# Layer-norm mean and scale on GpSimd, four batches at a time

**Profile.** One profiled execution on the slowest core, in us unless ns is written; L12 is line 12 of the kernel. 1 busy time (PEld: TensorE's weight loads), 2 busy tenths in 40 slices (PEclk: granted clock), 3 DMA queues, 4 the chain that ended last, 5 costly groups with the idle time before them and its releaser, 6 DMA issues. The chain is left out here.

```text
span 1246.2 us, 37568 instructions
## 1 busy us (share of the span) xinstructions
PE 1083.9 (87%) x12736; PEld 779.0 (63%) x12799; DVE 986.4 (79%) x2441; ACT 698.1 (56%) x1452; POOL 635.1 (51%) x1111
## 2 busy tenths in 40 slices
PE   3579999999999996938888888888885999999998
PEld 3558787787878775625555555555553566666665
DVE  7968888889888885747888878888883777777775
ACT  5446776767677673524454444445442665656664
POOL 3615554545455554353555555555564555555554
PEclk8779999999999998868888988899896999999999
DMA  9120000000000000000000000000000000000000
GB/s 255 25 75 7 8 4 6 5 4 6 4 6 4 6 1 2 1 4 8 6 6 4 6 4 6 4 6 6 4 1 1 2 10 11 9 8 8 8 9 9
DMA packets 26146, 17.53 MB, mean 14 GB/s; under 512 B 6966, under 2 KB 22636, under 8 KB 26092
## 3 DMA queue, kind: packets, MB, share of 16 engines
q1 hardware_dynamic: 24476, 15.57, 4.7%
q10 hardware_dynamic: 1616, 1.25, 0.3%
HBM read 14.71 MB, written 2.10 MB: 13 GB/s over the span
## 5 line engine op out<-in xcount | busy, mean ns | idle before, releaser
L625 POOL TENSOR_TENSOR prob_lo<-prob,prob_hi 128x512 f16<-128x512 f32 x128 | 148.4, 1159 | 190.8 <-ACT prob_hi L663 190.8
L1300 POOL TENSOR_TENSOR pr_lo<-pr,pr_hi 128x512 f16<-128x512 f32 x128 | 149.1, 1166 | 162.0 <-ACT pr_hi L1345 155.0
L1725 POOL TENSOR_TENSOR g_s<-g,g_s 128x512 f16<-128x512 f32 x128 | 145.7, 1159 | 141.4 <-ACT g_s L1758 141.4
L1344 ACT ACTIVATE pr<-bank 128x512 f32<-128x512 f32 x128 | 76.3, 596 | 174.8 <-PE bank L1567 169.0
L1857 DVE SCALAR_TENSOR_TENSOR g<-bank,cols,silu 128x512 f32<-128x512 f32 x128 | 94.0, 748 | 42.9 <-ACT silu L1751 21.0
L662 ACT ACTIVATE prob<-bank 128x512 f32<-128x512 f32 x128 | 76.3, 596 | 81.2 <-PE bank L898 66.2
L1751 ACT ACTIVATE silu<-bank,cols 128x512 f32<-128x512 f32 x128 | 86.9, 684 | 59.8 <-PE bank L118 58.9
L116 PE MATMUL bank<-xcT,qk 128*128 128x128 f16 x512 | 95.6, 224 | 8.7 <-DVE v_s L746 7.6
L1758 ACT ACTIVATE g_s<-g 128x512 f16<-128x512 f32 x128 | 79.8, 628 | 32.9 <-DVE g L1857 21.1
L116 PE MATMUL bank<-zT,up 128*128 128x512 f16 x256 | 98.2, 383 | 0.0
L118 PE MATMUL bank<-zT,up 128*128 128x512 f16 x256 | 98.0, 383 | 0.0
(11 more groups left out here) (303 smaller groups left out, 4026.9 us busy)
## 6 DMA issues: line engine op xcount, KB each, us to landing
ctx_in<-ctx SPq DMA_DIRECT2D x32, 64.0 KB, 1.8
ctx<-ctx SPq DMA_DIRECT2D x32, 64.0 KB, 1.8
x_out<-acc SPq DMA_DIRECT2D x8, 256.0 KB, 2.3
w_s<-L_ffn_W SPq DMA_DIRECT2D x1, 1024.0 KB, 10.2
wq_s<-L_xattn_w_q SPq DMA_DIRECT2D x1, 512.0 KB, 4.0
wk_s<-L_xattn_w_k SPq DMA_DIRECT2D x1, 512.0 KB, 5.2
wv_s<-L_xattn_w_v ACTq DMA_DIRECT2D x1, 512.0 KB, 6.8
wo_s<-L_xattn_w_o ACTq DMA_DIRECT2D x1, 512.0 KB, 7.9
```

The source lines that it names most:

```text
L625: pool.tensor_tensor(prob_lo[:, par, :], prob[:, par, :], prob_hi[:, par, :], ALU.subtract).then_inc(problo_done, 1)
L1300: pool.tensor_tensor(pr_lo[:, par, :], pr[:, par, :], pr_hi[:, par, :], ALU.subtract).then_inc(c_lo, 1)
L1725: pool.tensor_tensor(g_s[:, e % 2, c, 1, :], g32[:, c, :], g_s[:, e % 2, c, 0, :], ALU.subtract).then_inc(g_lo, 1)
```

**Starting point.**

| what | value |
|---|---|
| time, median of 3 (all) | 1247.05 us (1247.05, 1242.14, 1247.34) |
| span of the profiled execution | 1246.2 us |
| busy over the span | PE 87%, DVE 79%, ACT 56%, POOL 51% |
| 220 to 320 us (first attention), 100 us | PE 98.19, DVE 89.17, ACT 70.36, POOL 50.95 us busy; granted TensorE clock 1.00 |
| 120 to 440 us, waits of PE's own queue | for DVE v_s (L746) 6.3 us in 25 waits, none listed for POOL |
| POOL, 100 to 560 us, prob_lo (L625) | 1159 ns each; idle before it 162.3 us, all ended by ACT prob_hi |

**Computes.**

```python
def _layernorm(x, axis=-1, eps=1e-05):
    m = jnp.mean(x, axis=axis, keepdims=True)
    v = jnp.var(x, axis=axis, keepdims=True)
    return (x - m) / jnp.sqrt(v + eps)

# x: 32 batches of 128 rows x 128; ctx_1024 the same shape
x = x + jnp.tanh(g_xattn[0]) * _L0_xattn_ref(_layernorm(x, axis=-1), ctx_1024, ctx_1024, ...)   # 16 heads of 64
x = x + jnp.tanh(g_ffn[0])   * _L0_ffn_ref(_layernorm(x, axis=-1), ...)
x = x + jnp.tanh(g_xattn[1]) * _L1_xattn_ref(_layernorm(x, axis=-1), ctx_1024, ctx_1024, mask, ...)
x = x + jnp.tanh(g_ffn[1])   * _L1_ffn_ref(_layernorm(x, axis=-1), ...)
```

**Modification.** On GpSimd the loop over batches becomes a loop over four batches. The first four batches' groups come ahead of the loop. An iteration makes five groups (four of its first batch, one of its second), then one `layer_norm` over the four batches before, four columns wide, and then the other eleven groups. After the loop one `layer_norm` does the last four batches. No other engine's program changes.

```diff
-                for n in range(G):
+
+                for n in range(4 * G):
                     group(n, n % 2)
-                with pool.Fori(1, B) as b:
-                    for g in range(G):
-                        group(G * b + g, g % 2)
-                    wait_beside(pool, stat_done, b)
-                    layer_norm(pool, 1, b - 1, b - 1, 1)
+                with pool.Fori(1, B // 4) as s:
+                    for n in range(G + 1):
+                        group(4 * G * s + n, n % 2)
+                    wait_beside(pool, stat_done, 4 * s)
+                    layer_norm(pool, 1, s - 1, 4 * s - 4, 4)
+                    for n in range(G + 1, 4 * G):
+                        group(4 * G * s + n, n % 2)
                 pool.wait_ge(stat_done, B)
-                layer_norm(pool, 1, B - 1, B - 1, 1)
+                layer_norm(pool, 1, B // 4 - 1, B - 4, 4)
```

**After the run.** The kernel now needs 0.68% more time.

| | before | with the change |
|---|---|---|
| time, median of 5 (range) | 1247.34 us (1242.14 to 1247.98) | 1255.35 us (1253.48 to 1256.65) |
| ratio to before, 95% interval | | 1.0068 (1.0050 to 1.0086) |
| span of the profiled execution | 1246.2 us | 1253.7 us |
| time of that execution | not recorded | 1255.65 us |
| POOL busy over the span, instructions | 635.1 us, 1111 | 590.3 us, 871 |

The kernel became slower by 8.0 us, although GpSimd does 45 us less.

The account below looks back on a forecast made before the run. The prediction took TensorE, 98% busy, to bound the first attention stage. It added 7.7 us of stalls and 0.5 us for the last chain to 1247.05, about 1255, less 0.5 regained: 1254.5 us, between 1249.5 and 1259.

Parts of the forecast that it names:

- Fewer chains give nothing back: First attention stage, GpSimd: removing 24 of 32 short chains lies off the path and gives nothing back by itself.
- The length of the chain: GpSimd's chain in the loop: four columns wide, the power takes about 1.1 us and the chain 3.4 us.
- The stall: First attention stage: group 1 ends about 304.9, TensorE takes its low half at 303.81; 1.1 us wait, seven times, 7.7 us.
- No catching up within the stage: First attention stage: VectorE can't make up for the wait, its reciprocal follows the product at once; the whole pipeline shifts.
- 0.5 us taken off for what TensorE would regain at its short waits for VectorE: First attention stage: TensorE regains 0.5 us at its short waits on VectorE, subtracted from the 1255 us sum.
- the way to the other side: TensorE's waits for VectorE shrink after each stall, by up to the stall itself: 1247.5 us; chance of within 0.5%: 0.28.
- The last chain: End of the first attention stage: the last chain, after which the feed-forward stage starts, is longer by 0.5 us.

**Why the prediction was right, and where it missed.**

The main cause of the 8.0 us (1255.35 instead of 1247.34): in the changed kernel the layer-norm chain on GpSimd stands after group 0 of a batch, where GpSimd has 1.47 us until the next group is due, and lasts 3.40 us. Group 1's float16 remainder is therefore late, and TensorE, which bounds this stage and works in order, stands still for 0.96 us once in four batches. Four batches take 52.23 us instead of 51.27, and the seven stalls of the stage, the last one shorter, add 6.56 us. With the same four-wide chain moved back behind group 3 (3.46 us of room) the kernel took 1248.46 us beside 1248.12 for the kernel before. With the kernel before's own one-column chains put behind group 0, one in each batch, it took 1261.12 us.

- **Fewer chains give nothing back.** The prediction said that the work taken from GpSimd was off the path. GpSimd's busy time fell by 5.5 us in four batches, while TensorE's and VectorE's stayed (50.25 and 50.4 us; 45.76 and 45.77 us). With the chain behind group 3, which also has fewer chains than the kernel before, no time was gained.
- **The length of the chain.** It said 3.4 us, with 1.1 us for the power of four columns. The power took 1.01 us and the chain 3.40 us.
- **The stall.** It said 1.1 us, seven times, 7.7 us; measured were 0.96 us six times and 0.83 us once, 6.56 us by the start times of the statistics. The mechanism held, the size was a little too large. It took 303.81 us in the kernel before as the time at which TensorE takes group 1's remainder; that is the product's first matmul, with the other half, and the remainder's first follows at 303.87, but the whole product waits for the remainder, so the step stands. It scales as a wait should: with the chains in the loop cut to one column at the same place (the mean and scale of three of every four batches left out there) the stall was 0.41 us and the kernel took 1251.02 us.
- **No catching up within the stage.** It said that VectorE, right behind the stalled product, would shift along. VectorE's reciprocal had 0.99 us of idle time before it after the change, and the lag of VectorE's statistics grew by the stall each time and stayed between the stalls: 0.45 us ahead of the first one, 7.01 us behind the seventh.
- **The step that missed: 0.5 us taken off for what TensorE would regain at its short waits for VectorE.** These waits were 0.25 us each before (6.3 us in 25, from 120 to 440 us) and 0.25 us each after (6.1 us in 24). Nothing was regained there, and the way to the other side that was named, 1247.5 us by such a regain, did not come about.
- **The last chain.** It said 0.5 us more ahead of the next stage; the trace shows 0.55 us.
- **The sum, and luck in it.** The forecast was 1254.5 us and 1255.35 was measured, 8.0 us more than before. The stalls and the last chain explain 7.1 us of that. The rest is not shown to come from the change, and the executions differ by as much: the first statistics of the stage, ahead of any stall, started 0.45 us later with the change than before, and 1.1 us earlier than before in the kernel with the chain moved back, whose program is the changed one up to there. That the too large stall, the regain that did not come and this rest left an error of only 0.85 us is luck.

GpSimd and VectorE might also have got into each other's way. The Trainium skill, in "SBUF — State Buffer", section "SBUF: two separate sides", says that the two share a pair of SBUF ports as an exclusive lock, which a VectorE operation takes in some of its modes or, against a GpSimd operation that reads SBUF, with two inputs from SBUF. In this stage's program every `tensor_tensor` of VectorE takes one of its inputs from PSUM; whether another operation ran in such a mode no run here shows. Where one did, less work on GpSimd could by that rule have sped VectorE up. The trace shows no such effect: VectorE's busy time in four batches was 45.76 us before and 45.77 after, with GpSimd at 26.50 and 21.02 us.

The stall comes back regularly. In "Perfetto Trace Analysis", section "Optimization Strategy", the Trainium skill says that the same gap repeating on the engine that should be saturated can mean too few buffers. Here it was the order of work on another engine: one and the same chain, with the same buffers, stalled TensorE in one place and not in the other.

**What to carry to other kernels.**

An engine that is half idle still has no room at every place. Before moving or widening work on it, measure the gap at that very place in its order, and how early its next result is ready for the engine that bounds the stage; the work fits if it is no longer than both together. Before the change, group 1's remainder was ready at 302.91 us for a product at 303.81, 0.90 us early. With the gap of 1.47 us that makes 2.37 us behind group 0. Chains of 3.40 and 2.87 us exceed it by 1.03 and 0.50 us, and the stalls were 0.96 us, and 0.41 to 0.48 us. Behind group 3 the 3.40 us chain fitted in the gap of 3.46 us alone. The sum of the stalls gave most of the loss.

**What the runs showed of the hardware that was not expected.**

The power on GpSimd grows with the columns while the plain operations beside it hardly do: 553 ns for one column, 1008 for four and 1855 for eight in the loops, against about 192, 200 and 203 ns for a multiplication of the same widths. So four batches in one chain cost 3.40 us instead of 4 x 2.87 us, but the chain can't be kept as short as a narrow one.
